# Norm rows of the next batch moved behind a batch's first row maxima, and the expert sums put later behind their gathers

### What does this kernel compute?

```python
h = emb[x] + pe                                   # 4 x 512 x 256
n = layernorm(h)
q, k, v = split(n @ c_attn_w.T + c_attn_b)        # 16 heads of 16
q_lat, k_lat, v_lat = rope(q @ q2l_w.T + q2l_b), rope(k @ kv2l_w.T + kv2l_b), v @ kv2l_w.T + kv2l_b
att = softmax(causal((q_lat @ wqk_w.T + wqk_b) @ k_lat.T * 32 ** -0.5))
h = h + ((att @ v_lat) @ l2o_w.T + l2o_b) @ cproj_w.T + cproj_b
n = layernorm(h)
tidx, tw = route(n)                               # 4 of 16 experts, in 2 of 4 groups, weights
h = h + sum over tidx of tw * mlp_e(n) + mlp_shared(n)
...
```

### Which lines change?

For batches 2 and 3, the norm's statistics stay in the last group of the batch two before (phase 3), the second half of them a little earlier. The norm rows (`xnorm`, four operations of VectorE that write xn), the position sum of batch 3 (`embed`, POOL) and the projection's bias (`bias`, POOL, four operations) go from that group to the first group (phase 0) of the following batch: groups 4 and 8 in place of 3 and 7. `xnorm` stands there behind the first piece of maxima. In the experts, the sums of the first place start in step 30 and not 27, three units later; those of the second and third place one unit later. The gathers stay in the same steps.

```diff
--- before.py
+++ after.py
@@ -143,11 +143,12 @@
         if phase == 0 and b + 1 < B:
             extras += [(0.25, ("xT", b + 1, 0)), (0.33, ("xT", b + 1, 1))]
         if phase == 3 and b + 2 < B:
-            extras += [(0.02, ("stats", "norm1", b + 2, 0)), (0.49, ("stats", "norm1", b + 2, 1)),
-                       (0.70, ("xnorm", "norm1", b + 2)),
-                       (0.80, ("bias", b + 2, 0)), (0.90, ("bias", b + 2, 1))]
-            if b + 3 < B:
-                extras.append((0.73, ("embed", b + 3)))
+            extras += [(0.02, ("stats", "norm1", b + 2, 0)), (0.40, ("stats", "norm1", b + 2, 1))]
+        if phase == 0 and 1 <= b < B - 1:
+            extras.append((0.01, ("xnorm", "norm1", b + 1)))
+            if b + 2 < B:
+                extras.append((0.40, ("embed", b + 2)))
+            extras += [(0.62, ("bias", b + 1, 0)), (0.72, ("bias", b + 1, 1))]
         if b >= 1:
             extras += [[(0.77, ("yT", b - 1, 0)), (0.95, ("yT", b - 1, 1))],
                        [(0.30, ("cproj", b - 1, 0)), (0.50, ("cproj", b - 1, 1)), (0.56, ("stats", "tail", b - 1, 0)),
@@ -222,9 +223,9 @@
             if UNITS[done][0] == "S":
                 added.add(UNITS[done][1])
         pieces += chain.pop(0) if chain else []
-        for p, first, at in ((0, CH_UNITS + 2, CH_UNITS + 3),
-                             (1, FIRST_R[1] + FIRST_TILES // 2 + 2, FIRST_R[1] + FIRST_TILES // 2 + 5),
-                             (2, LAST_R + 3, LAST_R + 6)):
+        for p, first, at in ((0, FIRST_R[1] + 2, FIRST_R[1] + 6),
+                             (1, FIRST_R[1] + FIRST_TILES // 2 + 2, FIRST_R[1] + FIRST_TILES // 2 + 6),
+                             (2, LAST_R + 3, LAST_R + 7)):
             tile, tiles = PLACES[p]
             if n == first:
                 pieces += [("gather", t) for t in range(tile, tile + tiles)]
```

### What does the profiler show before the change?

One profiled execution on the slowest core, in us unless ns is written; L12 is line 12 of the kernel. 1 busy time (PEld: TensorE's weight loads), 2 busy tenths in 40 slices (PEclk: granted clock), 3 DMA queues, 4 the chain that ended last, 5 costly groups with the idle time before them and its releaser, 6 DMA issues.

```text
span 610.3 us, 11340 instructions
## 1 busy us (share of the span) xinstructions
PE 534.7 (88%) x3640; PEld 423.1 (69%) x3640; DVE 428.3 (70%) x949; ACT 271.8 (45%) x529; POOL 260.2 (43%) x250
## 2 busy tenths in 40 slices
PE   4867999979999779998997987588879987999997
PEld 3656665647767447775664664278879987999997
DVE  6676776685777776778868546958784436786795
ACT  2122345444453234453443335735646653666432
POOL 6825433370331250423306772505746036636660
PEclk9678799988998779999898857789999997999999
DMA  7359689789398568596894895425758666887772
GB/s 231 126 66 132 86 148 181 148 143 156 66 191 142 75 123 149 74 190 119 106 165 102 171 307 171 175 88 155 258 180 277 198 206 189 259 248 229 214 201 70
DMA packets 71895, 99.37 MB, mean 163 GB/s; under 512 B 8320, under 2 KB 51872, under 8 KB 71840
## 3 DMA queue, kind: packets, MB, share of 16 engines
q1 hardware_dynamic: 62336, 72.70, 56.5%
q0 software_dynamic: 6912, 18.88, 10.3%
q10 hardware_dynamic: 2592, 7.08, 3.4%
HBM read 35.58 MB, written 37.75 MB: 120 GB/s over the span
## 4 chain that ended last, share of the span: by engine, by line
PE 59%; DVE 20%; DMA 7%; issue 5%; POOL 4%; ACT 3%; SPq 1%; ACTq 0%; DVEq 0%; POOLq 0%
PE bank L1475 13%; PE bank L1534 6%; PE bank L667 6%; PE bank L697 5%; DVE rowmax L983 4%; PE bank L679 4%; PE bank L719 4%; PE bank L757 4%; PE bank L1405 4%; PE bank L738 4%; DVE prod L964 3%; POOL xg_dram L1376 2%; DMA qstack<-rowmaxT 2%; PE bank L1495 2%; PE bank L700 2%
## 5 line engine op out<-in xcount | busy, mean ns | idle before, releaser
L983 DVE TENSOR_REDUCE rowmax<-bank 128x1 f32<-128x512 f32 (+3 forms) x176 | 107.9, 635 | 54.0 <-PE bank L700 53.5
L837 ACT ACTIVATE probs<-bank 128x512 f32<-128x512 f32 x160 | 93.7, 599 | 90.5 <-PE bank L723 87.8
L572 POOL TENSOR_TENSOR prod<-prod 128x512 f32<-128x512 f32 x28 | 35.1, 1275 | 161.4 <-DVE prod L964 161.4
L1475 PE MATMUL bank<-wall,xb_hi 128*128 (+1 forms) x512 | 98.7, 291 | 5.3 <-DVE xb_lo L1425 4.4
L697 PE MATMUL bank<-kstack,qstack 96*128 96x512 f32 (+3 forms) x256 | 87.7, 403 | 4.8 <-DVE rowmax L983 3.6
L719 PE MATMUL bank<-qstack,kstack 97*128 97x512 f32 (+3 forms) x256 | 81.3, 387 | 6.7 <-DMA qstack<-rowmaxT 6.1
L1475 PEld LDWEIGHTS bank<-wall,xb_hi 128*128 128x128 f32 x512 | 82.0, 196 | 7.5 <-issue 7.2
L1376 POOL DMA_INDIRECT xg_dram<-xrow,slot x64 | 63.8, 997 | 46.1 <-DVE slot L1329 27.6
L1475 PE MATMUL bank<-wall,xb_lo 128*128 (+1 forms) x256 | 73.6, 288 | 0.0
L697 PEld LDWEIGHTS bank<-kstack,qstack 96*128 96x128 f32 x256 | 47.8, 213 | 24.8 <-DVE rowmax L983 15.4
L1484 ACT ACTIVATE hs<-bank 128x256 f32<-128x256 f32 x64 | 24.6, 384 | 72.2 <-PE bank L1475 72.1
(11 more groups left out here) (216 smaller groups left out, 1154.8 us busy)
## 6 DMA issues: line engine op xcount, KB each, us to landing
xg_dram<-zrow SPq DMA_DIRECT2D x48, 256.0 KB, 9.0
xg<-xg_dram SPq DMA_DIRECT2D x48, 256.0 KB, 2.9
y_dram<-ysb SPq DMA_DIRECT2D x48, 256.0 KB
qstack<-qlat_hi SPq DMA_DIRECT2D x32, 256.0 KB, 7.7
kstack<-krope_hi SPq DMA_DIRECT2D x64, 128.0 KB, 5.1
wraw<-in_experts ACTq DMA_DIRECT2D x18, 384.0 KB, 6.1
qstack<-qlat_lo SPq DMA_DIRECT2D x16, 256.0 KB, 9.3
kstack<-krope_lo SPq DMA_DIRECT2D x32, 128.0 KB, 4.7
```

The lines of the kernel that those rows point to most:

```text
L837: nc.scalar.activation(probs[:, k % P_SLOTS, :], st_banks[k % 3][:], ACT.Exp, scale=SCORE_SCALE).then_inc(st_exp, 1)
L983: nc.vector.tensor_reduce(rowmax[:, h0:h0 + heads, i], mx_banks[k % 2][:, 0:heads * width].rearrange("p (h w) -> p h w", h=heads), AX_X, A ...
L1475: mm = nc.tensor.matmul(bank[:, k * GU:(k + 1) * GU], lhs, moving(n, k, first, offsets), start=(j == 0), stop=(j == len(terms) - 1))
```

### How long did it take before?

| what | value |
|---|---|
| time, median of 3 runs | 610.46 us (609.15 to 611.83) |
| time of the profiled execution | 612.14 us |
| its span | 610.3 us |
| TensorE (PE) busy | 534.7 us (88%) |
| VectorE (DVE) busy | 428.3 us (70%) |
| ScalarE (ACT) busy | 271.8 us (45%) |
| GpSimd (POOL) busy | 260.2 us (43%) |
| mean granted clock of TensorE | 0.908 |
| the chain that ended last, by engine | PE 59%, DVE 20%, DMA 7%, issue 5%, POOL 4%, ACT 3% |

### What happened to the run time?

Faster: a run takes 2.8% less time than it did.

The changed kernel takes 591.73 us (median of 4 runs, 588.74 to 596.31) where the kernel before takes 610.11 us (4 runs, 609.15 to 611.83): 18.4 us less, a ratio of 0.9716 with a 95% interval of 0.9673 to 0.9758. The forecast was 593.5 us.

A forecast was written before the change was run, and what follows sets the result against it. The prediction took TensorE to bound both stretches except for holes that VectorE makes. Attention 11 us and experts 7.6 us sum to 18.6; less 1.5 given back, 610.5 - 17 gives 593.5 us, range 588 to 602.

The forecast's parts named there:

- The holes of the attention: Ends of groups 3 and 7: TensorE idle of 3.97 and 3.2 us and about 4 us of clock regained, 11 us.
- The step that failed: POOL: Attention, groups 3 and 7: POOL's sum and bias leave the stretch, so VectorE shares less of SBUF; no separate size.
- The first sum: Experts, first gather: sums three units later find their data there; 5.1 us of hole plus about 2.5 of clock, 7.6 us.
- the clock's term: Experts, behind the hole at the first gather: about 2.5 us regained from the low granted clock.
- What was given back: Norm rows before the second maximum, and a short wait for a gather whose buffer comes free later: 1.5 us lost.
- The rival in which later tiles each stop TensorE by 7.6 us: Experts: gather buffers freed late, two later tiles stop TensorE, attention's gain goes to another wait; 618 us, slower 0.03.
- Both large terms: Gains forecast at the attention's holes, 11 us, and at the experts' first gather, 7.6 us.

### Why the time came out as forecast, and which step was wrong

**The main cause.** VectorE stood in four norm operations (5.22 us in group 3) ahead of the last row maxima, and waited 5.95 us for the first gather in the experts, while TensorE needed its results. So it made TensorE stop at the ends of the attention's groups 3 and 7 and at the first sum of the experts (3.97, 4.20 and 5.09 us idle), and behind each of these stops TensorE ran for some microseconds at a granted clock of 0.50. The change takes the three stops away (0, 0.33 and at most 0.6 us are left there), and the time fell from 610.1 to 591.7 us. With the attention's half of the change alone the kernel took 595.4 us, with the experts' half alone 600.0 us; the kernel before, run beside these two, took 598.6 to 612.7 us (median 608.1), so by the times alone the experts' half is not clear of the scatter, and what each half is worth is read from the traces: about 11 us in the attention and 8.0 us at the first sum, less what was given back. The profiled executions differ by more, 21.5 us with both halves, 16.2 and 6.4 us with one (610.3 us before); the rest is clock in stretches that no edit touches, 1 to 3 us in each. Other stops that VectorE makes were not touched: at the end of group 6 TensorE idles 3.35 us before and after.

**The holes of the attention.** The forecast took 3.97 us and 3.2 of 4.20 us of idle time and about 4 us of clock, 11 us in all. The four stretches that hold the holes and the groups behind them (each from one transpose of the maxima to the next) are 12.1 us shorter (88.85 to 76.79 us, means of three and two profiles), but 1 us of that is clock behind the untouched stop at the end of group 6; where that clock was alike they are 10.5 and 11.0 us shorter. So the term was right, in kind and in size. Idle time fell by 3.1 and 3.0 us, since 0.87 us came back in each group as a wait for two other maxima, and in the group behind each hole the clock gave 2.45 us, where the forecast worked out 2.4 for the first.

**The step that failed: POOL.** The forecast said that POOL's position sum and bias leave the stretch and that VectorE is disturbed less for it. The position sum did not leave: it started at 131.02 us before and at 130.50 after, since a place in the list holds an operation back only if something ahead of it on its engine waits, and nothing there did. The bias did leave, but it waits for the norm rows wherever it is listed. Listing POOL's work later also was not needed: with the norm rows alone moved, and the statistics, the position sum and the bias in their old places in the list, the position sum started at 130.21 us, the bias waited for the norm rows until 135.58, and the kernel took 591.8 us.

**What POOL does cost, where the norm rows stay.** With the norm rows put back and the bias left in its new place the kernel took 594.4 us and the four stretches 82.9 us, half of the attention's gain; with the bias put back as well, so that the position sum had to wait behind it (it started at 133.55 us), 593.2 us and 82.2 us. The half is from one profile of each; the times lie 1 to 3 us above the whole change's, with runs that overlap. In the first the routing operations of group 7 took 0.23 us and not 0.65 to 0.72; in the second the norm rows of group 3 took 3.01 us and not 5.06. So the four norm operations, 1.37 us by themselves, stopped TensorE in part by what POOL ran beside them: the stretch of group 3 took 18.11 us with the position sum beside them and 16.06 without. Taking POOL's operations out of their way gave part of the gain; taking the norm rows out of the stretch gave all of it, and that this needs no other edit in the attention is measured by the 591.8 us. How much the earlier statistics did where the norm rows stayed was not measured by itself.

**The first sum.** The forecast was 5.1 us of hole and 2.5 us of clock, 7.6 us. The two units at the stop lost 8.0 us, 5.1 in the hole and about 3 at the low clock, so the clock's term was some 0.4 us too small. That VectorE waited for data which come at a fixed time, and not for its own four operations, is shown by the kernel before with the first sums one unit later: the wait fell by 2.78 us, a unit being 2.80 us, and the hole from 5.09 to 2.60 us. The loss then fell only from 8.0 to 5.7 us, as the clock fell behind the shorter hole too.

**What was given back.** The forecast put 1.5 us on the norm rows in their new place and on a gather whose buffer comes free later; about half of that came. The gather wait is there, 0.82 us at the fifth sum, and TensorE's lead on the kernel before, 22.1 us just behind the first sum's old stop, was 21.5 us at the last addition. The norm rows cost nothing that can be seen in their new place: groups 4 and 8 took 22.41 us each with them, and 22.39 and 22.40 us in the two profiles where the norm rows stood in the old place and the clock did not fall. The earlier second half of the statistics, which the forecast passed over, now stands ahead of two maxima that TensorE needs, and TensorE waits 0.87 us for them in groups 3 and 7. With the norm rows alone moved that wait is absent, and the stretch of group 3 took 14.50 us and not 15.41; but the next stretch then took 23.08 us and not 22.41, the hole of group 7 was 1.69 us and not 0.33, and the four stretches took 77.80 us, against 77.56. So a net cost of the earlier statistics is not shown. The rival in which later tiles each stop TensorE by 7.6 us and the time ends at 618 us did not come: one sum waited, under 1 us.

**How good the forecast was.** It was 593.5 us, and 591.73 was measured. Both large terms came out for the reason given (11 against about 11 us, 7.6 against 8.0), and less was given back than set aside. The step on POOL was wrong, but the sum held nothing for it beyond the norm rows' own place.

### What carries over to other kernels?

Before an operation is moved, ask what the engine that sets the end is waiting for, and move the work to where its own engine waits for others; here four short operations moved behind the next group's first piece gave about 11 us. When a wait for a DMA stands in the middle of an engine's queue, put the waiting piece later by as many units as the wait is long: here halving the hole gave back little more than a quarter of the loss, because the low clock behind it stayed. A place in a program's list is not a time; an engine with nothing to wait for runs ahead, so look at when its operations ran.

### What did the runs show of the hardware?

The granted clock was not the same from run to run for the same program on the same chip: the kernel before was granted 0.928 on average in an execution of 598.57 us and 0.902 in one of 612.68 us. One stretch of the attention that no edit touched, between the transposes behind groups 9 and 10, took between 21.91 and 26.86 us in the profiles of the kernels here. So a gain of this size is better read from stretches of the trace, and several of them, than from one pair of executions.

Behind holes of 2.60, 2.63, 3.97 and 5.09 us the clock stood at 0.50; behind holes of 0.59, 1.48 and 1.69 us the group that followed took its full-clock time (22.39, 22.40 and 22.41 us). After the hole of 2.60 us the low clock cost as much as after the one of 5.09 us, about 3 us. The length of the hole did not decide alone: in the 7 us behind the stop at the end of group 6 the clock was 1.00 on average after one hole of 2.12 us and 0.76 after others of 2.13 and 2.14 us, and 0.76 or 0.52 after holes of 3.35 us. Why it differed is open.

Operations of VectorE with SBUF operands alone grew beside POOL's: the four norm operations took 1.37 us undisturbed, 3.01 us beside one pair of POOL's operations and 5.06 us with the position sum as well, and a routing operation of 64 elements 0.23, 0.72 or 1.20 us, while the maxima, which read PSUM, kept their 0.69 us. The Trainium skill says in "SBUF — State Buffer", section "Who interferes with whom", that VectorE and GpSimd (POOL) share a pair of ports as an exclusive lock, held for a whole instruction; that `tensor_scalar` can contend for it, and an operation with two SBUF inputs does against a GpSimd operation that reads SBUF; and that `tensor_reduce` on this chip never does. The traces agree in that the norm rows (`tensor_scalar`) and the routing operation (two SBUF inputs) grew and the maxima (`tensor_reduce`) did not; that a lock held for whole instructions made them grow is not shown by these runs.
